# A fused stencil and adapter kernel on one core: the prologue in another order, the expert table made between the two halves of the first batch

### Which function is being tuned?

```python
# stencil, per batch f of 512x512 (one-sided differences at the borders)
df = -(_grad(A0*f, rows) + _grad(A1*f, cols)) + 0.5 * (_grad2(B0*f, rows) + _grad2(B1*f, cols)
      + _grad(_grad(B2*f, cols), rows) + _grad(_grad(B2*f, rows), cols))
x = maximum(f + df * dt[b], 0)
# adapter (A = 128, E = 16 experts)
hidden = gelu(x @ down_W.T + down_b)
hidden = hidden @ expert_W[idx].T + expert_b[idx] + domain_emb[idx]
x = hidden @ up_W.T + up_b + x
out = layer_norm(x) * ln_gamma + ln_beta
```

### Which lines change?

The border rows of three grids lie on partitions 0, 32 and 64, so that one matmul with 72 partitions takes the place of two accumulated ones, and they are loaded ahead of the weights. The up weights come before the down weights. The broadcast of dt, dt for the border and the ids are loaded by GpSimd's queue. SyncE loads the expert weights behind all grids. VectorE makes `c_xp` and `c_xm` within `row_ghosts` (`plus_grid`, `minus_grid`). ScalarE writes the first `u_ps` and `u` ahead of all table rows. TensorE makes the table after its work on the first half, ScalarE copies one group before the second `u_ps` and five after its weights. The sum U+D of the first half moves from VectorE to eight more transposes. ScalarE scales batch 1 after the first two `xT` and no longer ahead of them. Not shown: the selectors (five tiles on 72 partitions in place of seven on 8), their memsets, the two column ends stepping side by side, and the index arithmetic, which moves behind the first half (`expert_rows`).

```diff
@@ -186,8 +188,6 @@
                     sp.dma_start(rf[p0:p0 + NB, :, :], x[:, r0:r0 + 2, :]).then_inc(s["border_in"], 16)
             for side in range(2):
                 sp.dma_start(far_f[NB * side:NB * side + NB, :], x[:, (S - 1, 0)[side], :]).then_inc(s["border_in"], 16)
-            for q in range(4):
-                sp.dma_start(dt2[NB * q:NB * q + NB, :], dt_b.rearrange("(b a) -> b a", a=1)).then_inc(s["border_in"], 16)
 
             sp.dma_start(c_c[:, :, :], grid_v[1][0]).then_inc(grid_in["B0"], 16)
             sp.dma_start(c_xm[:, :, :], grid_v[0][0]).then_inc(grid_in["A0"], 16)
@@ -195,6 +195,7 @@
             sp.dma_start(c_z[:, :, :], grid_v[1][2]).then_inc(grid_in["B2"], 16)
             sp.dma_start(B1s, grid_v[1][1]).then_inc(grid_in["B1"], 16)
             sp.dma_start(c_ym[:, :, :], grid_v[0][1]).then_inc(grid_in["A1"], 16)
+            sp.dma_start(expert, expert_W.rearrange("e p a -> p e a")).then_inc(s["expert_in"], 16)
             sp.dma_start(f[:, 1, :, :], x_v[1]).then_inc(f_in[1], 16)
 
             def comb_store(n):
...
                                    base=first, pattern=[[-1, P + 4]], channel_multiplier=1).then_inc(s["wide_ready"], 1)
 
+            pool.dma_start(dt_all[:, :], dt_b.partition_broadcast(P)).then_inc(s["dt_in"], 16)
+            for q in range(4):
+                pool.dma_start(dt2[NB * q:NB * q + NB, :], dt_b.rearrange("(b a) -> b a", a=1)).then_inc(s["dt2_in"], 16)
...
@@ -359,13 +364,12 @@
         @block.scalar
         def _(act):
 
-            act.dma_start(downN, down_W).then_inc(s["down_in"], 16)
-            act.dma_start(upN.rearrange("p (c a) -> p c a", c=CB), up_W.rearrange("(c p) a -> p c a", p=P)).then_inc(s["up_in"], 16)
+            act.wait_ge(s["rows_zeroed"], 1)
             for n, grid in enumerate((A_grid[0], B_grid[0], B_grid[2])):
                 for side in range(2):
-                    r0 = (0, S - 4)[side]
-                    act.dma_start(grid_rows[4 * side:4 * side + 4, n, :], grid[r0:r0 + 4, :]).then_inc(s["rows_in"], 16)
-            act.dma_start(dt_all[:, :], dt_b.partition_broadcast(P)).then_inc(s["dt_in"], 16)
+                    r0, p0 = (0, S - 4)[side], 32 * n + 4 * side
+                    act.dma_start(grid_rows[p0:p0 + 4, :], grid[r0:r0 + 4, :]).then_inc(s["rows_in"], 16)
+            act.dma_start(upN.rearrange("p (c a) -> p c a", c=CB), up_W.rearrange("(c p) a -> p c a", p=P)).then_inc(s["up_in"], 16)
             act.wait_ge(s["vecs_zeroed"], 2)
...
-            act.dma_start(expert, expert_W.rearrange("e p a -> p e a")).then_inc(s["expert_in"], 16)
+            act.dma_start(downN, down_W).then_inc(s["down_in"], 16)
 
             act.wait_ge(s["weights_t"], 1)
...
@@ -445,22 +446,21 @@
                         act.wait_ge(s["comb_ps_ready"], e + 1)
                     act.activation(stages[n][:, e - first, 0:DD], y_ps[e % R][:, :] if e < E else upT[:, :], ACT.Copy).then_inc(s["comb_sb_ready"], 1)
 
-            act.wait_ge(s["bias_ready"], CB)
-            for n in range(2):
-                comb_rows(n)
+            act.wait_ge(s["weights_t"], 2)
+            act.activation(downT[:, :, :].rearrange("p c a -> p (c a)"), x_ps[0][:, :], ACT.Copy).then_inc(s["weights_ready"], 1)
             scale_half(0, 0, 0)
             scale_by_dt(0, 0)
-            comb_rows(2)
             act.wait_ge(grid_in["B2"], 16)
             for J in (slice(0, H + 1), slice(H + 1, DD)):
                 act.activation(c_z[:, :, J], c_z[:, :, J], ACT.Copy, scale=0.5).then_inc(s["z_ready"], 1)
-            comb_rows(3)
             act.wait_ge(s["seeded"], 5)
             centre_weights(0, 0, 0)
-            comb_rows(4)
+            act.wait_ge(s["bias_ready"], CB)
+            comb_rows(0)
             scale_half(0, 0, 1)
             centre_weights(0, 0, 1)
-            comb_rows(5)
+            for n in range(1, G):
+                comb_rows(n)
...
                 if known(b, 2):
                     statistics((b - 2) * 2 + 1, (2 * k + 1) % 4)
-                if isinstance(b, int) and b == 0:
-                    scale_by_dt(1, 1)
-                    scale_half(1, 1, 0)
-                    centre_weights(1, 1, 0)
                 if known(b):
...
@@ -495,12 +491,13 @@
 
                         act.wait_ge(comb_stored[2], 16)
                     act.activation(xT[:, c, :], x_ps[(c + k) % 2][:, :], ACT.Relu).then_inc(s["x_taken"], 1)
-                    if c == 1 and known(b):
+                    if c == 1:
                         if not last:
                             scale_half(b + 1, 1 - k, 0)
                             scale_by_dt(b + 1, 1 - k)
                             centre_weights(b + 1, 1 - k, 0)
-                        statistics((b - 1) * 2, (2 * (k - 1)) % 4)
+                        if known(b):
+                            statistics((b - 1) * 2, (2 * (k - 1)) % 4)
                 if last:
 
                     statistics((b - 1) * 2 + 1, (2 * k + 3) % 4)
...
@@ -527,47 +524,44 @@
         def _(pe):
 
             pe.wait_ge(s["wide_ready"], 3)
+
+            pe.wait_ge(s["rows_in"], 96)
+            pe.wait_ge(s["sel_ready"], 1)
+            for r in range(2):
+                bank = u_ps[:, :, :].rearrange("p t h -> p (t h)")[:, r * DD:r * DD + DD]
+                last = pe.matmul(bank, sels[:, r, :], grid_rows, start=True, stop=True)
+            last.then_inc(s["co_ps"], 1)
+            pe.wait_ge(s["up_in"], 16)
+            for c in range(CB):
+                last = pe.transpose(x_ps[1][:, c * P:c * P + P], upN[:, c * P:c * P + P], ident)
+            last.then_inc(s["weights_t"], 1)
+            for r in range(2):
+                last = pe.matmul(y_ps[2 + r][:, :], sels[:, 2 + r, :], grid_rows, start=True, stop=True)
+            last.then_inc(s["cz_ps"], 1)
+            pe.wait_ge(s["weights_ready"], 1)
+            pe.matmul(x_ps[1][0:2 * NB, :], sels[:, 4, 0:2 * NB], grid_rows, start=True, stop=True).then_inc(s["cf_ps"], 1)
+            pe.wait_ge(s["vec_sum"], 1)
+            pe.transpose(y_ps[1][:, 0:P], vec_a, ident).then_inc(s["vec_t"], 1)
+            pe.wait_ge(s["vec_ready"], 1)
+            for c in range(CB):
+                last = pe.matmul(y_ps[0][:, c * P:c * P + ROWS], upT[:, c * P:c * P + P], vecT[:, 0:ROWS], start=True, stop=True)
+            last.then_inc(s["bias_ps"], 1)
             pe.wait_ge(s["down_in"], 16)
             for c in range(CB):
                 last = pe.transpose(x_ps[0][:, c * P:c * P + P], downN[:, c * P:c * P + P], ident)
             last.then_inc(s["weights_t"], 1)
-            pe.wait_ge(s["up_in"], 16)
-            for c in range(CB):
-                last = pe.transpose(x_ps[1][:, c * P:c * P + P], upN[:, c * P:c * P + P], ident)
-            last.then_inc(s["weights_t"], 1)
-
-            pe.wait_ge(s["rows_in"], 96)
-            pe.wait_ge(s["sel_ready"], 1)
-            for r in range(2):
-                bank = u_ps[:, :, :].rearrange("p t h -> p (t h)")[:, r * DD:r * DD + DD]
-                pe.matmul(bank, sels[:, r, :], grid_rows[:, 0, :], start=True, stop=False)
-                last = pe.matmul(bank, sels[:, 2 + r, :], grid_rows[:, 1, :], start=False, stop=True)
-            last.then_inc(s["co_ps"], 1)
-            for r in range(2):
-                last = pe.matmul(y_ps[2 + r][:, :], sels[:, 4 + r, :], grid_rows[:, 2, :], start=True, stop=True)
...
-            pe.wait_ge(s["bias_ready"], CB)
-            pe.wait_ge(s["expert_in"], 16)
-            for e in range(E):
-                if e == 2:
-                    pe.wait_ge(s["cz_read"], 1)
-                if e >= R:
-
-                    pe.wait_ge(s["comb_sb_ready"], e + 1 - R)
-                pe.matmul(y_ps[e % R][:, :], expert[:, e, :], upT[:, :], start=True, stop=True).then_inc(s["comb_ps_ready"], 1)
+
+            def table_rows():
+
+                pe.wait_ge(s["bias_ready"], CB)
+                pe.wait_ge(s["expert_in"], 16)
...
@@ -576,15 +570,17 @@
                     return pe.matmul(x_ps[c][:, t_out * P:t_out * P + P], term[:, c * P:c * P + P], place, start=start, stop=stop,
                                      is_transpose=True, skip_group_check=True)
 
+                pe.wait_ge(s["weights_ready"], 2)
                 pe.wait_ge(s["cf_read"], 1)
                 pe.wait_ge(s["uv_done"], 1)
                 for c in range(2):
                     for t in range(T):
                         add(c, V[:, 0, t, :], (t + 1) % T, shift_down if t == T - 1 else ident, start=(t == 0))
-                pe.wait_ge(s["u_sum"], 1)
+
                 for c in range(2):
-                    for t in range(T):
-                        add(c, U[:, 0, t, :], (t - 1) % T, shift_up if t == 0 else ident)
+                    for term in (U, D):
+                        for t in range(T):
+                            add(c, term[:, 0, t, :], (t - 1) % T, shift_up if t == 0 else ident)
...
@@ -606,6 +602,7 @@
 
                 if isinstance(b, int) and (b, h) == (0, 0):
```

(114 more changed lines are left out.)

3 lines of the change are left out of this document (removed).

### What does the profiler show before the change?

How to read it: one execution, slowest core, us unless ns; L and a number is a source line. 1 busy time by engine, 2 the same in 40 slices (tenths; PEclk the granted TensorE clock), 3 DMA queues, 4 the chain that set the end, 5 groups by cost and what they waited for, 6 DMA issues and landing times.

```text
span 656.4 us, 12892 instructions
## 1 busy us (share of the span) xinstructions
PE 619.6 (94%) x3903; PEld 468.0 (71%) x3903; DVE 603.1 (92%) x909; ACT 542.8 (83%) x992; POOL 554.4 (84%) x484
## 2 busy tenths in 40 slices
PE   5873799999999999999999999999999999999994
PEld 2333578777778777887777777778877777777782
DVE  4769689999999999999999999999999999999975
ACT  1273588999999999999999999999999999999964
POOL 1035789999999999999999999999999999999961
PEclk9996799999999999999999999999999999999998
DMA  9854555777666666667776666666677766666452
GB/s 268 321 213 121 150 125 157 202 209 209 176 179 192 188 176 168 192 188 204 208 208 171 184 188 186 178 166 193 188 208 208 208 167 184 188 184 181 100 182 96
DMA packets 32881, 121.65 MB, mean 185 GB/s; under 512 B 3809, under 2 KB 4360, under 8 KB 28128
## 3 DMA queue, kind: packets, MB, share of 16 engines
q1 hardware_dynamic: 22320, 86.75, 35.4%
q0 software_dynamic: 9072, 33.03, 29.0%
q10 hardware_dynamic: 1472, 1.66, 0.9%
HBM read 50.09 MB, written 38.31 MB: 135 GB/s over the span
## 4 chain that ended last, share of the span: by engine, by line
PE 89%; DVE 4%; DMA 3%; ACT 2%; ACTq 1%; issue 1%; POOL 0%; DVEq 0%; POOLq 0%
PE x_ps L625 44%; PE x_ps L669 17%; PE y_ps L659 17%; PE y_ps L661 8%; DMA g<-in_L_cond_expert_W_dram 3%; PE x_ps L637 2%; PE y_ps L570 1%; DVE c_ym L785 1%; DVE c_yp L779 0%; DVE c_c L775 0%; ACT u_ps L419 0%; DVE c_yghost L822 0%; ACTq L367 0%; DVE g L911 0%; ACT u L401 0%
## 5 line engine op out<-in xcount | busy, mean ns | idle before, releaser
L335 POOL TENSOR_TENSOR C<-f,W 128x1024 f32<-128x1024 f32 x63 | 159.5, 2532 | 4.9 <-ACT W L429 0.8
L342 POOL TENSOR_TENSOR Yp<-u,c_yp 128x1020 f32<-128x1020 f32 (+1 forms) x63 | 149.6, 2375 | 0.0
L659 PE MATMUL y_ps<-comb,hT 128*128 128x512 f32 x256 | 131.0, 593 | 0.8 <-ACT hT L518 0.8
L669 PE MATMUL x_ps<-xT,downT 128*128 128x512 f32 x256 | 115.2, 593 | 0.7 <-ACT xT L497 0.7
L419 ACT ACTIVATE u_ps<-f,dt_u 128x1024 f32<-128x1024 f32 x64 | 71.4, 1116 | 51.0 <-DVE V L872 43.1
L661 PEld LDWEIGHTS y_ps<-wide,xbT 128*128 128x128 f32 x512 | 64.0, 140 | 67.5 <-issue 67.5
L896 DVE SCALAR_TENSOR_TENSOR y_ps<-y_ps,neg_mean,gamma 128x512 f32<-128x512 f32 x128 | 90.2, 751 | 4.6 <-ACT spent L476 4.6
L911 DVE SCALAR_TENSOR_TENSOR g<-y_ps,rstd,beta 128x512 f32<-128x512 f32 x128 | 89.7, 742 | 1.4 <-POOL rstd L349 1.2
L847 DVE TENSOR_TENSOR Z<-u_ps,c_z 128x1024 f32<-128x1024 f32 x63 | 77.2, 1225 | 13.8 <-ACT u_ps L419 10.0
L476 ACT ACTIVATE spent<-y_ps,neg_mean 128x512 f32<-128x512 f32 x128 | 86.9, 692 | 0.0
L625 PE MATMUL x_ps<-wide,Ym 128*128 128x128 f32 x504 | 76.5, 274 | 9.9 <-ACT xT L497 9.9
(11 more groups left out here) (143 smaller groups left out, 1248.2 us busy)
## 6 DMA issues: line engine op xcount, KB each, us to landing
f<-in_x_dram SPq DMA_DIRECT2D x32, 1024.0 KB, 4.9
out_dram<-g SPq DMA_DIRECT2D x64, 512.0 KB, 3.0
U<-D POOLq DMA_DIRECT2D x63, 512.0 KB, 5.1
comb<-comb_dram SPq DMA_DIRECT2D x32, 258.0 KB, 4.3
comb_dram<-staged SPq DMA_DIRECT2D x1, 1032.0 KB, 4.2
c_c<-in_L_cond_B_grid_dram SPq DMA_DIRECT2D x1, 1024.0 KB, 7.3
c_xm<-in_L_cond_A_grid_dram SPq DMA_DIRECT2D x1, 1024.0 KB, 10.0
c_z<-in_L_cond_B_grid_dram SPq DMA_DIRECT2D x1, 1024.0 KB, 16.1
```

Source lines behind the costliest of these rows:

```text
L335: pool.tensor_tensor(out=C[:, h, :, :], in0=f[:, k, :, J], in1=W[:, :, :], op=ALU.mult).then_inc(s["c_done"], 1)
L342: pool.tensor_tensor(out=Yp[:, h, :, 0:n], in0=u[:, k, :, lo:lo + n], in1=c_yp[:, :, lo:lo + n], op=ALU.mult).then_inc(s["y_done"], 1)
L659: pe.matmul(y_ps[t][:, :], hT[:, t * P:t * P + P], comb[:, k, 0:DD], start=True, stop=False, skip_group_check=True)
L669: last = pe.matmul(x_ps[(CB + k) % 2][:, :], downT[:, c, :], xT[:, c, :], start=(c == 0), stop=(c == CB - 1))
```

### How fast was the old version?

| | before |
|---|---|
| profiled execution, time | 658.21 us |
| span in the trace | 656.4 us |
| TensorE (PE) busy | 619.6 us, 94% |
| VectorE (DVE) busy | 603.1 us, 92% |
| GpSimd (POOL) busy | 554.4 us, 84% |
| ScalarE (ACT) busy | 542.8 us, 83% |
| mean granted clock of TensorE | 0.979 of full speed |
| chain that ended last | PE 89%, DVE 4%, DMA 3%, ACT 2% |

### What happened to the run time?

Slower: a run takes 1.6% more time than it did.

The changed kernel takes 668.07 us (median of 4 runs, 666.70 to 670.60) against 658.07 us before (4 runs, 657.69 to 658.38). The ratio is 1.0157, with a 95% interval of 1.0119 to 1.0194: slower by 10 us. The runs of the kernel before lie within 0.7 us, those of the changed one are spread over 3.9 us.

A forecast was written before the change was run, and what follows sets the result against it. TensorE was taken to bound the kernel from batch 1 on; its unbroken work would start near 65 us against 69.7, gaining 4 to 5 us: 653.4 us, with 649.5 to 657.0 in 8 of 10 cases.

The forecast's parts named there:

- 65 was forecast: Batch 0, after the table's other rows and ScalarE's xT copies: TensorE starts the second half near 65 us, against 69.7.
- that stretch had slack: Batch 1: its u_ps comes only after the table copies, taking away part of the gain again, but with slack; no size given.
- first product near 27 us: VectorE, batch 0: border work starts some 5 us earlier, 3.0 us idle vanish; first product 9.5 us earlier than 36.6 us.
- a first half that ends at 49 us: TensorE, batch 0: first half ends at about 59.8 - 11 = 49 us.
- 5 us of copies: ScalarE copies four table rows before the second u_ps, 1.2 us a row; u_ps at about 52 us instead of 56.0.
- forecast 13: Between batch 0's halves: the other twelve table rows take 11 to 13 us beside VectorE's second half; TensorE starts near 65.
- the second `u_ps` gives most of a gain back: Batch 0: most of the earlier start is lost as table and copies precede the second u_ps, about 52 us against 56.0.
- The slower way that the prediction named: TensorE's table, each row waiting for ScalarE's copy: 1.7 us a row, ending near 76 us, kernel about 662; slower chance 0.10.

### Why was the prediction wrong?

The prediction was 653.4 us, 4 to 5 us faster; the change makes the kernel 10 us slower, 668.07 us against 658.07. TensorE starts the second half of the first batch at 72.7 us where 65 was forecast, which is 7.7 us of the 14.7 between forecast and result; the other 7 or so arise in batch 1.

**The main cause is the place of the table, with ScalarE's copies of it.** With the table made between the two halves of the first batch, ScalarE's copies and its scaling of batch 1 moved with it, and all loads as before, the kernel before went from 657.86 to 669.21 us (ratio 1.0171, 1.0152 to 1.0190). With the table put back, the changed kernel went from 668.07 to 661.07 us. The way it does so: ScalarE copies the 18 table rows out and turns to batch 1 only at 72 us. So `u_ps` of batch 1 comes at 72.9 us in place of 66.8 and `u` at 74.4 in place of 59.5, GpSimd issues the transfer that adds D to U at 81.1 us in place of 73.7, and it needs 10.3 us to land, beside the loads of the next input and of two table rows, which SyncE issued only after the last store of the table. TensorE stands still for 6.75 us and runs at the lower clock for the next 4.5 us. When TensorE added D itself in batch 1, and the two transfers were left out, the changed kernel took 662.12 us, 6 us less, and its runs no longer spread.

**The step "that stretch had slack" failed.** The prediction saw that batch 1's `u_ps` would come after the copies and put nothing for it. It followed neither `u_ps` nor `u` to what hangs on them on GpSimd, nor to the transfer behind that. In the kernel before the transfer was issued at 73.7 us, and its transposes came at 83.0 us: with the longest landing there, 6.4 us, it had some 3 us to spare. The change issued it 7.4 us later (6.1 by `u_ps`, 1.4 more by `u`) and doubled its duration. TensorE wanted it at 84.75 us, so by the median landing of 5.1 us it would have waited 1.5 us, and the other 5 us of the wait are the longer landing. The prediction had no term for that: loads that SyncE holds back behind the stores of the table and then issues together with the transfer. With the place of the table changed alone, in the kernel before, the median landing would have been in time, and all 4.9 us that TensorE waited there are the longer one.

**The step "first product near 27 us" failed in the kernel as it was built.** It came at 37.1 us, since VectorE got the vectors of the weights at 23.8 us and not at 12.9. The prediction had the border work start as soon as its matmuls allow, and these were done earlier; the wait for the vectors, which had not mattered, now ends last. The up weights, which go ahead of the vectors in ScalarE's queue, are issued 2.8 us later than before and the last of the vectors 1.3 us later, while the large grids are issued some 1.9 us earlier, and all of these small loads then run beside the grids. With the eight small loads issued ahead of the grids the first product came at 26.6 us, as forecast, and the second half started at 62.2 us (forecast 65). So the start was right under a condition that was taken for granted. Even so that kernel took 661.17 us, not 653: in its fastest run a start 7.6 us earlier was used up in batch 1 by 4.5 us of waiting for the same transfer and 2.2 us at the lower clock behind it.

**That 62 comes near 65 is in part luck.** The terms of the forecast, a first half that ends at 49 us and 5 us of copies, add to 54 us for the second `u_ps`, and it went on with 52. Against this, the first half was put at 22 us from the first product and took 17.9 in that kernel: beside the sum U+D, two more things shortened it. VectorE no longer waited 2.0 us for ScalarE's `c_z`, and the last sixteen transposes took 1.8 us in place of 3.6, at the higher granted clock.

**Right were** the order of what follows the first half and its lengths: the second `u_ps` came 4.0 us after the first half's end (forecast 5), and TensorE's next work 13.5 us after that (forecast 13). It was right too that the second `u_ps` gives most of a gain back; in the changed kernel it even came 3.1 us later than before (59.1 us against 56.0), with the first half ending at 55.1 us. The table itself was not slow: 0.89 us a row against the 1.2 us of the sum. The slower way that the prediction named, a table at 1.7 us a row that ends near 76 us, is not what happened: it ended at 69.2 us.

Why the small loads are late is read from the queues. Between 9 and 25 us of the changed kernel the trace has, for SyncE's queue (q1) and ScalarE's (q10):

```profile
q1 hardware_dynamic: 946, 5.89, 91.1%
q10 hardware_dynamic: 751, 0.55, 10.6%
```

The columns are packets, MB and share of the 16 engines. The two queues passed packets in like numbers, but those of ScalarE's queue were of 0.7 KB and those of the grids of 6.2 KB. The loads of the up weights, in the changed kernel and in the one before (KB, us from issue to landing):

```profile
U<-in_L_cond_up_W_dram ACTq DMA_DIRECT2D x1, 256.0 KB, 17.1
U<-in_L_cond_up_W_dram ACTq DMA_DIRECT2D x1, 256.0 KB, 5.7
```

In the one before they were issued 4.2 us ahead of the first grid. The Trainium skill, page "DMA: Bandwidth & Descriptors", section "Queues, rings and completion order", says that each DMA engine takes turns between its queues packet by packet; the trace agrees as far as it goes, with 751 packets beside 946 as the profile counts them, and by that rule a load of many small packets beside one of large packets moves at the pace of the large ones.

The clock is the smaller part. Behind the 6.75 us of idleness the granted clock was 0.51 for 4.5 us, and four transposes took 1.06 us in place of 0.60. The Trainium skill, page "TensorE: Matmul & The Clock Gate", Part 1, section "What's actually happening", states that the idle engine runs at 1.2 GHz and the busy one at 2.4; the trace agrees, with 0.85 us from one group of four to the next against 0.44.

**What stays open.** The losses do not add: the loads moved ahead gain 6.9 us, the table put back 7.0, both together 6.5, since with the table ahead TensorE waits until 30.2 us for the expert weights, which stand behind the grids. So with the small loads early the place of the table made no difference (661.17 us between the halves, 661.60 ahead of the first), while it cost 7.0 us with the loads as the change has them and 11.4 with those of before. A kernel with the small loads early, the expert weights at their old place and the table ahead was not run. That the slow landing of the transfer comes from the loads beside it is well supported: with two of them held back the first addition landed after 4.5 us in place of 10.3, and the next one, which they then met, took 10.7; in two other kernels in which the load of the next input was issued within 1 us ahead of it, the addition took 9.4 and 10.4 us. But the kernel with the loads held back took 666.89 us (662.97 to 667.66), which does not tell it from the changed one, so the price of this alone is not shown. Why the kernel with the small loads first varies by 4.5 us from run to run was seen in no trace.

### What carries over to other kernels?

Work that is moved off the path of the first step must be followed to what its engine does next and to the buffers that it occupies: ask of each later consumer (here `u`, its products and the transfer behind them) how much time it has to spare. Loads that stand behind a late store in one engine's order will start together, also those that need nothing of the store, and can meet the transfer that had its slack taken. Before the start of a stage is put earlier, list every load that it will wait for, not only the one that ends last now, and issue the small ones ahead of the large; here this gained 6.9 us in one kernel and nothing in the other, where a further load ended last.

### What did the runs show of the hardware?

An accumulating transfer of 512 KB within SBUF, issued by GpSimd, landed after 4.6 us at best, 5.1 us in the median and 10.3 us at worst in the same kernel; the worst was beside a load of 1 MB and two of 258 KB, and with the 1 MB load and one of the others held back it took 4.5 us. A load of 256 KB in packets of 0.7 KB (the mean of its queue) landed after 5.7 us when issued ahead of the large loads of the other queue, and after 17.1 us beside them.
